# Row of maxima ahead of a head's result in the queue; two places and another order for GpSimd's sums

### What is the reference?

```python
# layer 0, for each image: group norm, 8-head attention, projection, residual
xn = group_norm(x, norm_w, norm_b)
qkv = jnp.einsum('bchw,oc->bohw', xn, qkv_w)
q, k, v = jnp.split(qkv.reshape(Bx * NUM_HEADS, 3 * head_dim, N), 3, axis=1)
attn = jnp.einsum('bct,bcs->bts', q * scale, k * scale)
attn = jax.nn.softmax(attn, axis=-1)
h = jnp.einsum('bts,bcs->bct', attn, v).reshape(Bx, Cx, Hx, Wx)
x = jnp.einsum('bchw,oc->bohw', h, proj_w) + proj_b[None, :, None, None] + x
# layer 1, for each image: one attention with q = k = Wq x + bq, v = Wv x + bv
attention = jax.nn.softmax(jnp.einsum('bnd,bdm->bnm', q, k), axis=-1)
out = gamma[0] * jnp.einsum('bcj,bij->bci', v, attention) + x
```

### What was edited?

In the queue, `max_row(h, 1)` now stands right behind `move_a(h - 1, 1)` and ahead of `place_head(h - 2)`, which itself moves behind `return_inverses(h - 1)`; `max_row(h + 1, 0)` and the second half's denominators move ahead of the weight loads. GpSimd's sum of the second half of the queries goes into `hf[:, half(1)]` rather than into `e_add`, so the first tile of a half no longer waits for the other half's low sum. GpSimd's order within a head is another. The buffer `inverse` now is the second half of `ha`, which `copy_a(h, 1)` on ScalarE writes, so that copy waits until the head before has been scaled (`h_scaled`). Two steps of the last projection move by one tile.

```diff
+        inverse = ha[:, HALF:N]
...
+        def sum_of(h, n):
+
+            return hf[:, half(1)] if n and h < LAST else e_add[:]
...  (return_inverses)
-                if done:
-
-                    sp.wait_ge(h_in, 16 * 2 * NH * done)
+                for i in (1, 2):
+                    sp.wait_ge(moved[i], 16 * (done + 1))
...  (the queue, image)
                     if h:
                         move_a(b, h - 1, 1)
+                    max_row(b, h, 1)
                     if h + 2 < HEADS:
                         move_high(b, h + 2, 0)
                     if h:
                         spread_denominators(b, h - 1, 1)
-                    if h > 1:
-                        place_head(b, h - 2)
                     if h + 2 < HEADS:
                         move_low(b, h + 2, 0)
-                    max_row(b, h, 1)
+                        twin_q(b, h + 2, 0)
                     if h == LAST:
                         wait_filled(b, LAST_PROJECT)
                         load_wv1(0)
-                    if h + 2 < HEADS:
-                        twin_q(b, h + 2, 0)
+                        place_head(b, h - 2)
                     if h:
                         return_inverses(b, h - 1)
+                    if 1 < h < LAST:
+                        place_head(b, h - 2)
                     if h == LAST:
                         load_wp(3)
                     if h < LAST:
                         move_a(b, h, 0)
+                        max_row(b, h + 1, 0)
                     if h + 2 < HEADS:
-                        moves(b, h + 2, 1)
+                        move_high(b, h + 2, 1)
+                    if h < LAST:
+                        spread_denominators(b, h, 0)
+                    if h + 2 < HEADS:
+                        move_low(b, h + 2, 1)
+                        twin_q(b, h + 2, 1)
                     if h + 4 <= HEADS:
                         load_wqk(h + 4)
...
-                    if h < LAST:
-                        spread_denominators(b, h, 0)
-                        max_row(b, h + 1, 0)
                     if h + 2 < HEADS:
                         twin(b, h + 2)
...  (GpSimd, add_tile)
-                    e = eh[j % 2]
+                    e, total = eh[j % 2], sum_of(h, j // QT)
                     if j % QT == 0:
-
-                        pool.wait_ge(add_lo, (b * HEADS + h) * NH + j // QT)
-                        added(nc.gpsimd.tensor_tensor(e_add[:], e[:, half(0)].bitcast(F32), e[:, half(1)].bitcast(F32), ALU.add))
+                        added(nc.gpsimd.tensor_tensor(total, e[:, half(0)].bitcast(F32), e[:, half(1)].bitcast(F32), ALU.add))
...  (GpSimd, order within an image)
                 for h in range(HEADS):
+                    add_tile(h, 0)
                     if h:
                         low_sum(h - 1, 1)
-                    add_tile(h, 0)
-                    if h > 1:
+                    add_tile(h, 1)
+                    if h == LAST:
                         low_head(h - 2)
-                    add_tile(h, 1)
                     add_tile(h, 2)
+                    if 1 < h < LAST:
+                        low_head(h - 2)
                     if h:
                         merge_head(h - 1)
-                    low_sum(h, 0)
+                    if h == LAST:
+                        low_sum(h, 0)
                     add_tile(h, QT)
-                    if h == LAST:
+                    if h < LAST:
+                        low_sum(h, 0)
+                    else:
                         scale_head(h - 1)
                     add_tile(h, QT + 1)
+                    if 0 < h < LAST:
+                        scale_head(h - 1)
                     if h < LAST:
                         add_tile(h, QT + 2)
-                    if 0 < h < LAST:
-                        scale_head(h - 1)
...  (ScalarE, copy_a)
-                    if n and h == 0 and b:
-                        act.wait_ge(tail_rest, NH * b)
+                    if n and (b or h):
+                        act.wait_ge(h_scaled, b * LAST + h)
...  (TensorE, image)
-                        if h == LAST and j in (4, 5):
-                            project_last(j - 4, 0, 2)
+                        if h == LAST and j in (5, 6):
+                            project_last(j - 5, 0, 2)
```

More of the change, by code:

```diff
@@ L235, in attention_kernel @@
             k_h1_f = [shared.enter_context(nc.sbuf_tensor(f"k_h1_f{i}", [P, N], F32)) for i in range(2)]
-            inverse = shared.enter_context(nc.sbuf_tensor("inverse", [P, HALF], F32))
             x_in = shared.enter_context(nc.sbuf_tensor("x_in", [P, KT, N], F32))
@@ L243, in attention_kernel @@
         k_h1 = [sb(f"k_h1{i}", [P, N], F32R) for i in range(2)]
-        head_low = sb("head_low", [P, HALF], F32R)
         x_r = sb("x_r", [P, KT, N], F32R)
@@ L260, in attention_kernel @@
         ha = sb("ha", [P, N])
+        inverse = ha[:, HALF:N]
         ha_other, hb = sb("ha_other", [P, HALF]), sb("hb", [P, HALF])
-        head_high = sb("head_high", [P, HALF], F32R)
+        head_high, head_low = sb("head_high", [P, HALF], F32R), sb("head_low", [P, HALF], F32R)
         e_add = sb("e_add", [P, HALF])
@@ L700, in add_tile @@
                     pool.wait_ge(e_hi, b * TILES + h * ST + j + 1)
-                    e = eh[j % 2]
+                    e, total = eh[j % 2], sum_of(h, j // QT)
                     if j % QT == 0:
-                        pool.wait_ge(add_lo, (b * HEADS + h) * NH + j // QT)
-                        added(nc.gpsimd.tensor_tensor(e_add[:], e[:, half(0)].bitcast(F32), e[:, half(1)].bitcast(F32), ALU.add))
+                        added(nc.gpsimd.tensor_tensor(total, e[:, half(0)].bitcast(F32), e[:, half(1)].bitcast(F32), ALU.add))
                     else:
                         for a in range(2):
-                            added(nc.gpsimd.tensor_tensor(e_add[:], e_add[:], e[:, half(a)].bitcast(F32), ALU.add))
+                            added(nc.gpsimd.tensor_tensor(total, total, e[:, half(a)].bitcast(F32), ALU.add))
                 def low_sum(h, n):
@@ L713, in low_sum @@
                     pool.wait_ge(b_filled, unit)
-                    nc.gpsimd.tensor_tensor(e_low[:], e_add[:], e_high[:].bitcast(F32), ALU.subtract).then_inc(add_lo, 1)
+                    nc.gpsimd.tensor_tensor(e_low[:], sum_of(h, n), e_high[:].bitcast(F32), ALU.subtract).then_inc(add_lo, 1)
                     pool.wait_ge(add_lo, unit + 1)
                 def merge_head(h):
-                    c, done = half(h % 2), b * LAST + h
+                    c, done = half(0), b * LAST + h
                     for i in range(3):
@@ L736, in scale_head @@
                     pool.wait_ge(rden_back, 16 * NH * (b * LAST + h + 1))
-                    c = half(h % 2)
-                    nc.gpsimd.tensor_tensor(hf[:, c], hf[:, c], inverse[:], ALU.mult).then_inc(h_scaled, 1)
+                    c = half(0)
+                    nc.gpsimd.tensor_tensor(hf[:, c], hf[:, c], inverse, ALU.mult).then_inc(h_scaled, 1)
                     pool.wait_ge(h_scaled, b * LAST + h + 1)
@@ L746, in low_head @@
                     nc.gpsimd.tensor_tensor(
-                        head_low[:], hf[:, half(h % 2)], head_high[:].bitcast(F32), ALU.subtract
+                        head_low[:], hf[:, half(0)], head_high[:].bitcast(F32), ALU.subtract
                     ).then_inc(h_lo, 1)
@@ L882, in high_sum @@
                     act.wait_ge(b_filled, unit)
-                    nc.scalar.activation(e_high[:], e_add[:], ACT.Copy).then_inc(add_hi, 1)
+                    nc.scalar.activation(e_high[:], sum_of(h, n), ACT.Copy).then_inc(add_hi, 1)
                 def copy_a(h, n):
@@ L898, in copy_b @@
                     if h == LAST:
-                        act.wait_ge(h_lo, b * LAST + LAST - 1)
+                        act.wait_ge(add_lo, (b * HEADS + LAST) * NH)
                         nc.scalar.activation(hf[0:D, half(1)], ps[D:P, :], ACT.Copy).then_inc(b_taken, 1)
@@ L915, in head_hi @@
                         act.wait_ge(h_in, 16 * 2 * NH * done)
-                    nc.scalar.activation(head_high[:], hf[:, half(h % 2)], ACT.Copy).then_inc(h_hi, 1)
+                    nc.scalar.activation(head_high[:], hf[:, half(0)], ACT.Copy).then_inc(h_hi, 1)
                 def tail_hi_piece(i):
@@ L951, in image @@
                 act.wait_ge(hi_done, 1 + b * TILES + HEADS * ST)
-                act.wait_ge(h_added, (b + 1) * LAST)
+                act.wait_ge(h_scaled, (b + 1) * LAST)
                 nc.scalar.activation(ha[D:P, half(1)], bank["acc"][0:D, half(0)], ACT.Copy).then_inc(tail_a, 1)
@@ L1191, in add_b @@
                     dve.wait_ge(a_taken, (b + 1) * UNITS)
-                    dve.wait_ge(h_lo, b * LAST + LAST - 1)
+                    dve.wait_ge(add_lo, (b * HEADS + LAST) * NH)
                     nc.vector.tensor_tensor(
@@ L1270, in image @@
                 dve.wait_ge(b_filled, (b + 1) * HEADS * NH)
-                dve.wait_ge(h_in, 16 * 2 * NH * (b + 1) * LAST)
```

### What did one profiled run look like?

How to read it: one execution, slowest core, us unless ns; L and a number is a source line. 1 busy time by engine, 2 the same in 40 slices (tenths; PEclk the granted TensorE clock), 3 DMA queues, 4 the chain that set the end, 5 groups by cost and what they waited for, 6 DMA issues and landing times. The chain is left out here.

```text
span 3293.7 us, 36053 instructions
## 1 busy us (share of the span) xinstructions
PE 2930.8 (89%) x11664; PEld 2242.7 (68%) x11664; DVE 2176.7 (66%) x3438; ACT 1722.7 (52%) x2275; POOL 1420.4 (43%) x1119
## 2 busy tenths in 40 slices
PE   5988999889998899887998889988899888998888
PEld 4665776667766677665776667766687666876666
DVE  4766767657776576665766667666676666766665
ACT  2665436664366543665436554465544655455553
POOL 2556125660256503665036550365513554145641
PEclk9999999999999899998999999999999999998899
DMA  8333224332243222432134321343313433133320
GB/s 285 95 92 79 80 69 110 82 79 71 71 112 82 76 69 83 110 81 73 64 86 111 89 62 63 91 108 90 89 45 85 114 82 90 41 96 105 78 53 26
DMA packets 170970, 285.54 MB, mean 87 GB/s; under 512 B 71200, under 2 KB 71328, under 8 KB 167328
## 3 DMA queue, kind: packets, MB, share of 16 engines
q1 hardware_dynamic: 170784, 283.25, 31.1%
HBM read 135.08 MB, written 28.02 MB: 50 GB/s over the span
## 5 line engine op out<-in xcount | busy, mean ns | idle before, releaser
L844 ACT ACTIVATE eh<-ps_s 128x1024 fp32r<-128x1024 f32 (+1 forms) x640 | 602.0, 941 | 929.3 <-PE ps_s L1471 703.1
L1111 DVE TENSOR_REDUCE mx_half<-ps_misc 128x1 f32<-128x512 f32 x992 | 680.8, 690 | 510.6 <-PE ps_misc L1464 483.9
L1166 DVE TENSOR_TENSOR el<-ps_s,eh 128x512 fp32r<-128x512 f32 x1024 | 693.8, 681 | 198.5 <-ACT ps_s L847 172.1
L708 POOL TENSOR_TENSOR e_add<-e_add,eh 128x512 f32<-128x512 f32 x496 | 636.0, 1282 | 86.3 <-ACT eh L844 52.6
L847 ACT ACTIVATE ps_s<-ps_s 128x1024 f32<-128x1024 f32 (+1 forms) x640 | 598.6, 935 | 0.0
L1470 PE MATMUL ps_s<-q_hh,k_hl 128*128 128x512 f32 x896 | 391.1, 436 | 185.7 <-DMA q_lm<-mx 136.1
L1532 PE MATMUL ps_acc<-eh,v_all 128*128 128x512 f32 x1024 | 419.3, 419 | 0.0
L714 POOL TENSOR_TENSOR e_low<-e_add,e_high 128x512 fp32r<-128x512 f32 x128 | 165.4, 1292 | 503.8 <-issue 500.6
L1471 PE MATMUL ps_s<-q_lm,k_h 65*128 65x512 f32 x896 | 371.9, 415 | 0.0
L1470 PEld LDWEIGHTS ps_s<-q_hh,k_hl 128*128 128x128 f32 x896 | 178.1, 199 | 269.5 <-issue 196.5
L1548 PE MATMUL ps_acc<-el,v_all 128*66 128x512 f32 (+1 forms) x1024 | 342.9, 418 | 5.2 <-DVE el L1166 5.1
(11 more groups left out here) (173 smaller groups left out, 5212.3 us busy)
## 6 DMA issues: line engine op xcount, KB each, us to landing
w_qk<-qk_hl SPq DMA_DIRECT2D x70, 512.0 KB, 3.7
w_v<-v_hl SPq DMA_DIRECT2D x22, 1024.0 KB, 5.6
x_in<-in_x SPq DMA_DIRECT2D x8, 2048.0 KB, 7.9
x_mid<-in_x SPq DMA_DIRECT2D x8, 2048.0 KB, 10.3
out<-x_mid SPq DMA_DIRECT2D x16, 1024.0 KB, 4.4
ha_other<-ha SPq DMA_DIRECT2D x112, 128.0 KB, 2.2
inverse<-rden_row SPq DMA_DIRECT2D x112, 128.0 KB, 3.1
k_hl<-q_hh SPq DMA_DIRECT2D x96, 128.0 KB, 2.2
```

Of the source, the lines that this page charges most:

```text
L708: added(nc.gpsimd.tensor_tensor(e_add[:], e_add[:], e[:, half(a)].bitcast(F32), ALU.add))
L844: nc.scalar.activation(eh[i % 2][:, 0:width], src, ACT.Exp, scale=scale).then_inc(e_hi, 1)
L1111: drain(nc.vector.reduce_max(mx_half[h % 2][:, t, n : n + 1], misc(pair), AX_X), what)
L1166: low = nc.vector.tensor_tensor(el[i % 2][:, c], bank[S[j % 2]][:, c], eh[i % 2][:, c].bitcast(F32), ALU.subtract)
```

### How fast was the old version?

| What | Value |
|---|---|
| median of three runs | 3292.04 us |
| profiled execution, its own time | 3295.5 us |
| span from its first to its last instruction | 3293.7 us |
| TensorE (PE) busy | 2930.8 us, 89% |
| VectorE (DVE) busy | 2176.7 us, 66% |
| ScalarE (ACT) busy | 1722.7 us, 52% |
| GpSimd (POOL) busy | 1420.4 us, 43% |
| mean granted clock of TensorE | 0.951 |
| queue (SP) waits for GpSimd's `head_low` in `place_head`, L561 | 252.1 us in 55 waits |
| ScalarE's exponents wait for GpSimd's sums, L844 behind L708 | 224.8 us in 56 waits |

### What was expected?

The prediction took TensorE to bound the heads of layer 0, stopping for the row of maxima. It summed 3292 - 305 - 25 + 20 = 2982, put at 2965 us, between 2900 and 3050 us 8 times in 10.

### Did it help?

The kernel now needs 10.9% less time.

The changed kernel takes 2935.21 us (median of four runs, 2933.74 to 2937.17) against 3291.51 us for the kernel before, run beside it: a ratio of 0.8913, 95% interval 0.8891 to 0.8936, or 356 us less. The profiled execution spans 2932.5 us.

What follows compares the result with a forecast made beforehand.

Steps and rivals of the forecast that it cites:

- the term for the second row's stalls: In 48 heads, TensorE's wait for the second row of maxima: removing 4.1 us idle plus 2.3 us clock each, about 305 us.
- the main step: In the queue, taking the second row of maxima out from behind the wait for head_low: about 305 us less.
- The row itself was ready; the in-order queue held it: In the head shown, the row went out at 1464.99 us, once GpSimd had made head_low, behind an earlier head's result.
- Against that stands what now comes later: `low_head`: On GpSimd and in the queue, low_head, merge and the inverses move back: 0 to 60 us allowed for new waits.
- a little lower: ScalarE's exponents, freed from late sums by the removed waits: forecast put at 2965 us instead of 2982.
- 25 us for moving the first row of the next head: First row moved ahead of the weight loads: 25 us with its share of clock, of 60.0 us called issue.
- A stall costs, besides its idle time, some 2.3 us through half clock: After a stall TensorE runs 4.81 us at clock 0.50, for 11 matmuls that take about 2.6 us at full speed.
- 20 us for new waits: New waits, above all in the last head and the projection, which a faster TensorE reaches sooner: 20 us added.
- The way to slower: Late inverses make copy_a of the second half hold ScalarE 8 us in each of 56 heads: near 3415 us.

### Why was the prediction right, and which of its steps were not?

The main cause: TensorE bounds this part, and twice in nearly every head it stood still for a row of maxima that was ready but stood in the queue behind other transfers' waits. With both rows moved ahead and nothing else, the kernel took 3069.51 us against 3298.12 us for the kernel before beside it, 229 of the 356 us. Most of the rest is a second wait that lay in the shadow of the first: GpSimd held the sums of a tile back behind `low_head`, and ScalarE's exponent, and then TensorE, waited for them. Moving `low_head` behind the sums as well gave another 99 us (2970.47 us). In the trace before both ends are seen, the exponent released at 1464.37 us and TensorE, by the row, at 1467.19 us:

```profile
1464.37 1.02 ACT L844 ACTIVATE eh<-ps_s 128x1024 fp32r<-128x1024 f32 x1 [4.24 <-POOL e_add L708]
1467.19 0.77 PE L1470 MATMUL ps_s<-w_v 128*128 128x512 f32 x1 [4.19 <-DMA w_v<-mx]
```

The mechanism of the main step was right. That the forecast of 2965 us came within 30 us is in part luck: the term for the second row's stalls, 305 us, was 158 us too large (moving that row alone brought 147 us), and what made up for it were gains that the sum had too small or only among the costs.

Point by point:

- "The row itself was ready; the in-order queue held it": right. Put ahead of the earlier head's result, its waits fell from 199.5 to 4.7 us; with the queue's old order put back into the changed kernel they were 250.4 us, and the time 3351.07 us.
- Taking the second row out from behind the wait for `head_low` "is worth about 48 x (4.1 + 2.3) = 305 us": this step failed as put. Moving that row alone brought 147 us (3150.61 us), because 92 us of waits for `eh` stepped into its place (13.8 to 106.1 us). The sum held only since the change also reorders GpSimd's work.
- "Against that stands what now comes later: `low_head`": mis-priced. The prediction had the later `low_head` only among the costs, up to 60 us, and ScalarE freed from late sums as "a little lower", 17 us. The move was a gain of 99 us on top of the two rows; with GpSimd's old order alone put back, the changed kernel took 105 us longer.
- 25 us for moving the first row of the next head, out of 60.0 us of waits called issue: mis-sized. All 48 of these waits were for that row, and moving it took away 81 us, 59.7 us of it idle time.
- A stall costs, besides its idle time, some 2.3 us through half clock: right in size over the whole, for the long stalls. 48 x 2.3 = 110 us were forecast; TensorE's busy time fell by 122.3 us for the same matmuls, with the mean granted clock going from 0.951 to 0.991. In one image of the trace before (1209 to 1571 us), seven of the twelve stalls for a row, of 2.9 to 5.9 us, were followed by a granted clock of 0.50 to 0.64 over the next 4.8 us; the other five, all for the first row and of 0.6 to 0.9 us, were followed by full clock. In another image one stall of 2.95 us was followed by full clock as well. The Trainium skill, "TensorE: Matmul & The Clock Gate", section "HAM oscillation — how this bites in real kernels", describes a kernel whose waits between groups of matmuls send the array back to its low clock each time anew. The trace before agrees for the long waits: after one of 4.19 us the granted clock was 0.50 for 4.81 us.
- 20 us for new waits, above all in the last head: right in size and place. 18.8 us in eight waits for `copy_a`, one in the last head of each image, are new. Their cause is not the copy's new wait for the scaling: with only the two rows and `low_head` moved, where the copy has no such wait, they were 18.9 us. The exponent ahead of the copy starts 2.43 us late, behind sums that in the last head still come after `low_head`.
- The way to slower, inverses that come back so late that `copy_a` of the second half holds ScalarE: it did not happen. In one head after, the scaling ended at 1315.49 us and that copy began at 1322.19 us, 6.7 us later; the estimate was some 7 us. ScalarE's waits in the whole trace after hold none of this copy.

The second place for the sums is not where time came from: with one place and the low sums back where they stood, the changed kernel took 2935.70 us against 2935.21 us.

GpSimd's additions are long: one of 128x512 took 1290 ns there, and a subtraction of that size 681 ns on VectorE. The Trainium skill, "Trainium Architecture — The Big Picture", section "The five engines, in one table", has streaming elementwise work half as fast on GpSimd as on VectorE. The trace agrees: the ratio here is 1.9.

### What carries over to other kernels?

In an in-order queue, put the transfer that the bounding engine waits for ahead of any that waits for a slow engine, and look at what the queue waits for just ahead of it. Before pricing the removal of a wait, look for what else ends shortly before it: here ScalarE's exponent was 4.24 us late behind GpSimd's sums within the same stall, and with the second row alone moved 92 of some 195 us came back as waits for that exponent. The same holds in reverse: with GpSimd's new order under the queue's old one, the exponents' waits for sums fell from 224.8 to 27.3 us, and the kernel took 3351.07 us, no less than before.

### What did the runs show of the hardware that had not been expected?

Not every stall of TensorE costs clock. With both rows moved, a wait of 1.28 us was followed by a full granted clock, and one of 3.23 us by 0.67 over the next 5.11 us (columns as in the windows above):

```profile
1395.96:1400.00 4.04, 2.31 (x9) 1.50 (x10) 1.87 (x4) 3.07 (x4) 3.81 (x4) 1.00 0.49 78
1423.66:1426.89 3.23, 0.01 (x1) 0.00 (x1) 0.00 (x0) 1.07 (x2) 3.07 (x3) 1.00 0.83 188
1426.89:1432.00 5.11, 5.11 (x14) 3.44 (x15) 2.58 (x4) 4.35 (x6) 4.37 (x5) 0.67 0.83 294
```

And a short wait can cost more than the idle time that the trace shows for it. With both rows moved, a head with a wait of 1.5 us for `eh` took 29.52 us, at full granted clock throughout; with `low_head` moved as well, a head without it took 27.16 us. Of the 2.36 us between them 1.64 us are idle time and the rest is busy time, 27.88 against 27.16 us for the same number of matmuls. Why these matmuls took longer at the same clock stays open.
